# Depthwise 3x3 convolution with input-made taps on one Trainium2 core: three pooling passes, one evacuation and a few PE products moved or dropped at the last change of batch

**Profiler page.** One profiled execution on the slowest core, in us unless ns is written; L12 is line 12 of the kernel. 1 busy time (PEld: TensorE's weight loads), 2 busy tenths in 40 slices (PEclk: granted clock), 3 DMA queues, 4 the chain that ended last, 5 costly groups with the idle time before them and its releaser, 6 DMA issues.

```text
span 1241.4 us, 8265 instructions
## 1 busy us (share of the span) xinstructions
PE 991.9 (80%) x2634; PEld 469.7 (38%) x2634; DVE 899.8 (72%) x740; ACT 864.0 (70%) x852; POOL 184.7 (15%) x93
## 2 busy tenths in 40 slices
PE   0003999897788899889688889898949989999995
PEld 0003543443333444434233354343424335445442
DVE  0000888895778788788478788887848787999986
ACT  6888778732666678764367577885427667999995
POOL 0000100000000000000000000000000002998885
PEclk9999999999799999999889989999989999999998
DMA  9999999999999999999999999999999996999998
GB/s 397 422 422 420 375 407 427 426 427 426 427 426 427 413 371 426 426 428 425 426 427 427 426 409 386 426 427 426 427 425 428 425 427 267 418 424 423 420 422 372
DMA packets 70698, 514.56 MB, mean 415 GB/s; under 512 B 7936, under 2 KB 8704, under 8 KB 9088
## 3 DMA queue, kind: packets, MB, share of 16 engines
q1 hardware_dynamic: 42864, 312.71, 60.8%
q10 hardware_dynamic: 27792, 201.34, 38.5%
HBM read 312.69 MB, written 201.33 MB: 414 GB/s over the span
## 4 chain that ended last, share of the span: by engine, by line
DMA 66%; ACT 13%; PE 8%; DVE 7%; issue 3%; SPq 1%; ACTq 1%; POOL 0%; DVEq 0%; POOLq 0%
DMA out_dram<-outs 33%; DMA slots<-x_dram 29%; PE tile_ps L692 8%; ACT outs L563 6%; DVE outs L857 5%; DMA out_dram<-slots 5%; ACT slots L517 3%; ACT tile_ps L575 2%; DVE outs L879 2%; ACT outs L562 1%; SPq L423 1%; ACT outs L583 0%; ACTq L528 0%; ACT slots L583 0%; DVE slots L860 0%
## 5 line engine op out<-in xcount | busy, mean ns | idle before, releaser
L692 PE MATMUL tile_ps<-slots,mats 128*128 128x510 f32 (+3 forms) x1894 | 816.8, 588 | 107.7 <-DVE outs L879 106.2
L857 DVE SCALAR_TENSOR_TENSOR outs<-slots,taps,outs 128x1020 f32<-128x1020 f32 (+1 forms) x432 | 553.8, 1282 | 179.9 <-ACT outs L563 169.2
L692 PEld LDWEIGHTS tile_ps<-slots,mats 128*128 128x128 f32 x1894 | 360.0, 193 | 557.2 <-issue 550.6
L517 ACT ACTIVATE slots<-slots 128x2048 f32<-128x2048 f32 x184 | 349.8, 1902 | 95.0 <-DMA slots<-x_dram 94.9
L563 ACT ACTIVATE outs<-slots,weights_sb,taps 128x2040 f32<-128x2040 f32 x144 | 298.8, 2075 | 0.0
L562 ACT ACTIVATE outs<-weights_sb 128x8 f32<-128x8 f32 x144 | 30.7, 213 | 237.9 <-DMA out_dram<-outs 226.4
L879 DVE TENSOR_TENSOR outs<-outs,tile_ps 128x1024 f32<-128x1024 f32 x144 | 174.9, 1215 | 9.5 <-PE tile_ps L692 8.8
L466 POOL TENSOR_SCALAR_AFFINE_SELECT mats<-taps 128x128 f32<-128x128 f32 x27 | 18.3, 699 | 915.6 <-PE tile_ps L692 548.0
L692 PE MATMUL tile_ps<-slots 128*128 128x510 f32 (+3 forms) x328 | 116.0, 502 | 8.4 <-ACT outs L583 5.0
L692 PE MATMUL tile_ps<-weights_sb 128*48 128x144 f32 x164 | 26.3, 315 | 113.9 <-ACT tile_ps L514 111.1
L857 DVE SCALAR_TENSOR_TENSOR tile_ps<-slots,taps,tile_ps 128x1530 f32<-128x1530 f32 (+2 forms) x49 | 87.7, 1789 | 4.6 <-ACT tile_ps L575 4.5
(11 more groups left out here) (50 smaller groups left out, 153.9 us busy)
## 6 DMA issues: line engine op xcount, KB each, us to landing
slots<-x_dram SPq DMA_DIRECT2D x283, 1024.0 KB, 19.9
out_dram<-outs ACTq DMA_DIRECT2D x169, 1024.0 KB, 9.3
out_dram<-slots ACTq DMA_DIRECT2D x22, 1024.0 KB, 16.0
slots<-x_dram SPq DMA_DIRECT2D x7, 2048.0 KB, 28.4
out_dram<-slots ACTq DMA_DIRECT2D x2, 512.0 KB, 7.9
halo<-x_dram SPq DMA_DIRECT2D x12, 64.0 KB, 20.8
weights_sb<-weights_dram SPq DMA_DIRECT2D x1, 461.5 KB, 24.5
```

Source lines behind the costliest of these rows:

```text
L517: act.activation(x_t, x_t, ACT.Copy, accum_out=to).then_inc(pooled, 1)
L692: return nc.tensor.matmul(out_ap, lhsT, rhs, start=start, stop=stop)
L857: return V.scalar_tensor_tensor(o, xr, tap(n, k), o, ALU.mult, ALU.add)
```

**Timings so far.**

| what | value |
|---|---|
| median of 3 runs | 1242.94 us (1237.26 to 1242.99) |
| the profiled execution's own time | 1243.09 us |
| its span in the profile | 1241.4 us |
| granted TensorE clock, mean | 0.964 |
| PE busy | 991.9 us (80%) |
| DVE busy | 899.8 us (72%) |
| ACT busy | 864.0 us (70%) |
| GpSimd busy | 184.7 us (15%) |
| DMA traffic | 514.56 MB, mean 415 GB/s |

**Reference program.**

```python
b, c, h, w = x.shape                       # 4, 192, 256, 256, float32
pooled = x.mean(axis=(2, 3))
t = pooled @ w1.T                          # 48 hidden values
t = gamma * (t - running_mean) * jax.lax.rsqrt(running_var + EPS) + beta
t = jax.nn.relu(t)
wt = (t @ w2.T + b2).reshape(b * 192, 1, 3, 3) * MASK    # taps 0..3 of 9 are kept
out = conv_general_dilated(x.reshape(1, b * c, h, w), wt, padding=1, feature_group_count=b * 192) + bias
```

**Change tried.** Three edits around the change to the last batch. The poolings of the last three kept tiles of that batch stand one step earlier in ACT's order. At the first tile of the last batch, ACT makes the second tile's left-tap product before it evacuates the first tile's top rows. The two `keep_warm` products at the end of `net` (their results are not read) are left out for the last batch.

```diff
+HASTE = 3
...
             elif kind == "keep":
-                at[(b - 1) * TPB + min(S + m + LATE, TPB - 1)].append(x)
+                late = LATE - (b == B - 1 and m >= KL - HASTE)
+                at[(b - 1) * TPB + min(S + m + late, TPB - 1)].append(x)
...
                 elif FIRST_L <= n < NT - 2:
                     seed_last(n + 1)
-                    top_last(n)
+                    if n > FIRST_L:
+                        top_last(n)
                     z_last(n + 1)
+                    if n == FIRST_L:
+                        top_last(n)
...
-                keep_warm(hid_ps, 2)
+                if b < B - 1:
+                    keep_warm(hid_ps, 2)
```

**Forecast.** The prediction took DMA, at about 427 GB/s, to bound the kernel; gains of 0.4, 0.7 and about 0.2 us summed to some 1.3, from 1242.9 to about 1241.6. It forecast 1241.5 us, range 1236.5 to 1244.5 us.

**Effect.** Run time stayed within half a per cent, up by 0.23%.

| | before | after |
|---|---|---|
| median | 1242.76 us (1236.49 to 1247.16, 19 runs) | 1245.02 us (1241.0 to 1248.66, 19 runs) |
| ratio after to before | | 1.0023 (95% interval 1.0013 to 1.0034) |
| the profiled execution's own time, its span | 1243.09 us, 1241.4 us | 1242.15 us, 1240.4 us |

The change made the kernel slower by about 0.23% (2.9 us; the medians lie 2.3 us apart). The ratio is taken from all runs of both kernels and is not the quotient of the medians. The profiled execution after the change is one of its quicker ones. It was already 3.4 us ahead of the one before when 380 MB had moved, long before the first changed instruction; only some of that lead was left at the end. So the two traces are compared here by distances from a common point, not by their clocks.

A forecast was written before the change was run, and what follows sets the result against it.

The forecast's parts named there:

- the hole of some 9 us: At the last change of batch, fifteen microseconds from 1040 us with DMA share 0.55, 0.00 and 0.62: lost transfer time.
- The strongest way to the other side: ACT pooling a step sooner waits for its load, holding the store that releases the batch's last tile; 4 us slip: 1245.6 us.
- Most of such a slip is hidden: At the store releasing the batch's last tile: most of a slip expected hidden, because it queues behind an earlier store anyway.
- The earlier poolings gain 0.4 us by the network's first part: Network's first part runs under the previous tile's work; only 0.4 us of PE's 1.23 us wait for the last pooling counted.
- Dropping the unread products gains 0.7 us: Before the last batch's first tile, PE runs 0.69 us of unread products; leaving them out gives 0.7 us.
- The second tile's product early gains about 0.2 us: Fills 2.39 us that ACT waits for PE; PE, continuously busy, releases the next evacuation, so only about 0.2 us counted.
- the bad case: Store releasing the batch's last tile slips 4 us; hole grows about as much less 1.3, to about 1245.6 us.

**Why the prediction was wrong: the hold was seen, and taken as hidden.**

The forecast was 1241.5 us, in a range from 1236.5 to 1244.5 us. The main cause of the measured outcome, 1245.02 us against 1242.76 us (1.0023, interval 1.0013 to 1.0034), is a store held in ACT's program order. A pooling moved one step sooner met a load that had not landed; behind it stood the store of tile 140, finished 2.84 us earlier; the landing of that store is what lets the batch's last tile start, and the work at the change of batch follows from there. With the poolings alone the kernel took 1.0017 of the time before (1.0002 to 1.0032); with the same poolings and the stores of tiles 140 and 141 put ahead of them 0.9992 (0.9978 to 1.0007). A fit over all 167 runs of the eight kernels gives the held store 2.1 us (0.6 to 3.6). It gives the second edit, ACT's new order at the first tile of the last batch, another 1.3 us (0.2 to 2.5), for which no mechanism is shown.

- *What bounds the kernel: the DMA, and the hole of some 9 us in it at the last change of batch.* This held. The traffic from 434 to 445 MB, which spans the hole, took 38.0 us before and 40.0 us after, and in these two traces nothing behind it won that back. Part of the 2.0 us goes with the clock (last point): without a held store, but at a lower clock than before, the other kernels took 38.3 to 41.2 us.
- *The strongest way to the other side: a pooling meets a load that has not landed and holds the store that releases the last tile.* This was the right mechanism, and it was what happened.
- *Most of such a slip is hidden, because that store queues behind an earlier one anyway, so the slip was put at nothing in the sum.* **This step failed.** From the pooling in the step of tile 139 to the issue of the store the distance grew from 3.65 to 6.78 us, by 3.13 us. The store then took 8.67 us from issue to landing instead of 10.07 us, so 1.40 us was hidden and 1.75 us arrived at the start of tile 143 (15.54 us instead of 13.79 us). With the poolings alone the slip was 3.75 us, of which 2.29 us arrived. After the change the earlier store was still in flight at the new issue (it let tile 142 start at 1024.81 us), and that did not make the late issue free. The Trainium skill, page DMA: Bandwidth & Descriptors, section Queues, rings and completion order, says that each DMA engine takes the descriptors of a ring in order. This is compatible with the traces, but no run here shows the rings one by one, and the order alone would not have told that less than half of the slip is absorbed. Why it is so little stays open.
- *The earlier poolings gain 0.4 us by the network's first part.* The term was right in size: the first taps are read 0.38 us after the store of tile 143 instead of 0.83 us. It was won behind a store that itself came 1.70 us late.
- *Dropping the unread products gains 0.7 us.* Between the store of tile 143 and the first tile's products 2.21 us passed instead of 2.72 us, 0.51 us less for these two terms together, where 0.4 and 0.7 us were expected. The unread products' time up to the first tile's products, 0.63 us, is gone; but the taps' products ran slower, 2.26 us for 16 of them after where 24 took 2.42 us before. Alone, the dropped products measured 0.9997 (0.9981 to 1.0013), which neither confirms nor refuses 0.7 us in 1242.
- *The second tile's product early gains about 0.2 us.* **By the runs this term probably has the wrong sign.** For the first two stores it gained nothing: from the evacuation of tile 144 to its store 3.53 us passed before and after, although ACT's idle time moved (1.30 us ahead of the next evacuation after, none before). The third store left 0.91 us earlier behind the first (6.87 us instead of 7.78 us), in all four kernels with the new order, and the kernel was not faster for it. The edit alone measured 1.0011 (0.9994 to 1.0029), and the fit puts it at a loss of 1.3 us (0.2 to 2.5).
- *What the sum left out: the clock at the first tile.* From the first tile's products to its evacuation 5.49 us passed before and 6.43 us after; the granted clock in that stretch was 0.69 before and 0.58 after. With the other terms this closes the account of the two traces to the store of tile 144: 1.70 - 0.51 + 0.94 = 2.13 us later (35.01 against 32.88 us after the common point). The 0.94 us is not shown to be the change's doing: from the store of tile 143 to the first evacuation the clock stood at 0.79 in the trace before and at 0.54 to 0.65 in all seven others, 0.65 with only ACT's order at tile 144 changed and nothing on PE.

The range ended at 1244.5 us because the bad case was given as 1245.6 us and then argued away. That the bad case lies near the measured time is in part chance: it was 4 us of slip less 1.3 us of gains, where the hold cost about 2.1 us and the gains did not come. What stays open is how the new order at tile 144 costs time. The kernel with the whole change and the stores ahead still measured 1.0017 (1.0001 to 1.0033), although its hole was as short as that of the poolings alone with the stores ahead (38.6 us both); it has the new order, and in its trace 2.2 us were lost after 445 MB, in the tail. So putting the stores ahead is not shown to make the whole change free.

**What to carry to other kernels.**

A wait placed on an engine that also issues DMAs, where it is not yet met, delays the transfers issued behind it, as the pooling's wait did here to the store (2.84 us). Before an operation with a wait is moved forward, look at which store stands next in that engine's order and who waits for its landing; if that store is on the chain, put it first. A wait's idle time in the profile (0.79 us here) can hide its price, so compare the end of the producer with the issue of the store. And where executions of one kernel spread over 10 us, compare two traces by distances from the last common instruction, and what one trace shows with the times of many runs: here the trace before had the highest clock of all eight at the change of batch.

**What the runs showed of the hardware that was not expected.**

- The 1 MB store of tile 140 took 10.07 us from issue to landing before, 8.67 us after and 8.60 us with the poolings alone: of an issue that came 3.13 and 3.75 us late only 1.4 and 1.5 us were made up, though an earlier store was still in flight and the DMA moved 1 MB per 2.46 us (1.0486 MB at 427 GB/s).
- The store of tile 140 was held by an unmet wait ahead of it in ACT's order, not by the work: it left at 1022.39 us when the load of the pooling ahead had landed (1022.38 us), and before the change at 1022.84 us, ahead of a pooling that ran only at 1023.18 us.
- At the change of batch, with PE in the small network and its waits (1.23 us of idle time before, 1.08 us after) or just behind it, the granted clock fell to the lower of its two levels (1.2 of 2.4 GHz) for a stretch that differed between traces: from the store of tile 143 to the first evacuation its mean was 0.79 before, 0.60 after, and 0.54 to 0.65 in the six other kernels. The two unread products (four rows of the trace) took 0.69 us before, at the full clock, and 1.20 us at the lower one in the three other kernels that keep them.
- The tail spreads as well: from 445 MB to the end (514.5 MB) the traces took from 0.4 us less to 4.3 us more than the 164.9 us before. The three above 0.3 us (1.4, 2.2 and 4.3 us) all have the new order at tile 144; the fourth kernel with it took 0.1 us more.
